# A selective scan with half of its recurrence on TensorE, and operands split one stage earlier

### What is the reference?

```python
# xn: normalized inputs (b, t, c); Bd, C: (b, t, s); a: decay (b, t, s)
h = 0                                              # state (b, s, c)
for t in range(128):
    h = clip(a[:, t, :, None] * h + Bd[:, t, :, None] * xn[:, t, None, :], -CLIP, CLIP)
    y[:, t] = sum_s(C[:, t, s] * h[:, s, :])       # then y + D * xn, gated
```

### What was edited?

In the scan, groups 0 and 1 of the recurrence are grown on TensorE: the decay of a step is put on the diagonal of a 128x128 tile by ScalarE, and an f32 matmul of it with the old state accumulates onto the outer products in PSUM. VectorE clips these two groups straight from PSUM and handles groups 2 and 3 as before. The order of rows of the split operands is by group, so the outer products are made with 64 rows instead of 128, two groups in either half of the rows. `outputs` writes each group to its own 32 columns and 32 PSUM partitions, for 4 steps at a time, and y is turned every 4 steps. xn and Bd are split in the input stage (ScalarE rounds xn, GpSimd the rest) and sent as two parts; Bd of all steps is loaded once, and GpSimd spreads it with one operation of 256 elements per step, signalled step by step.

```diff
 # input stage, ScalarE (keep_xn) and GpSimd
+                        act.activation(xn_high[s][:, :, :], xn[s][:, :, :], ACT.Copy).then_inc(xn_high_ok[s], 1)
                         act.wait_ge(xnT_raw[s], n)
...
+                        pool.tensor_tensor(xn_low[s][:, :, :], xn[s][:, :, :], xn_high[s][:, :, :].bitcast(f32), ALU.subtract).then_inc(xn_low_ok[s], 1)
...
+                        pool.tensor_copy(bd_high[s][:, :, :], bd[s][:, :, :]).then_inc(bd_high_ok[s], 1)
...
+                        pool.tensor_tensor(bd_low[s][:, :, :], bd[s][:, :, :], bd_high[s][:, :, :].bitcast(f32), ALU.subtract).then_inc(bd_low_ok[s], 1)
 # scan, GpSimd
-                    for t in range(HALF):
-                        ins = pool.tensor_tensor(bd_diag[k][:, t, :, :],
-                                                 bd_part[k][:, t, :].unsqueeze(1).to_broadcast([PARTS * B, B, N_STATE]),
-                                                 same_batch[:, :].unsqueeze(2).to_broadcast([PARTS * B, B, N_STATE]), ALU.mult)
+                    for tt in range(HALF):
+                        pool.tensor_tensor(bd_diag[k][:, tt, :, :],
+                                           bd_all[:, bass.ds(c * STEPS + (k * HALF + tt), 1), :].to_broadcast([128, 2 * BG, N_STATE]),
+                                           same_batch[:, :, :].rearrange("p g b -> p (g b)").unsqueeze(2).to_broadcast([128, 2 * BG, N_STATE]),
+                                           ALU.mult).then_inc(bd_ok[k], 1)
 # scan, TensorE
-                        mm = pe.matmul(PS[:, 2 * (j % 2) + g // 2, (g % 2) * DI:(g % 2 + 1) * DI],
-                                       bd_diag[k][:, tt, g * BG:(g + 1) * BG, :].rearrange("p b s -> p (b s)"), x_part[k][:, tt, :],
-                                       start=True, stop=True)
+                    for g in (0, 2, 1, 3):
+                        rows, own_batches = slice(g // 2 * 2 * ROWS, (g // 2 + 1) * 2 * ROWS), slice(g % 2 * BG, (g % 2 + 1) * BG)
+                        mm = pe.matmul(PS[:, bank(j, g), (g % 2) * DI:(g % 2 + 1) * DI], bd_diag[k][rows, tt, own_batches, :].rearrange("p b s -> p (b s)"),
+                                       x_part[k][rows, tt, :].bitcast(f32r), start=(g % 2 == 0), stop=(g == G - 1))
...
+                def grow(c, j):
+                    pe.wait_ge(diag_ok, c * STEPS + (j + 1))
+                    pe.wait_ge(pe_state, c * STEPS + (j + 1))
+                    for g in range(ON_PE):
+                        mm = pe.matmul(PS[:, bank(j, g), (g % 2) * DI:(g % 2 + 1) * DI], diag[:, j % DIAGS, g, :],
+                                       state[(j - 1) % RING][:, g, :], start=False, stop=(g % 2 == 1))
+                    mm.then_inc(pe_grown, 1)
...
-                        mm = pe.matmul(PS[0:WIDE, 4 + 2 * k + g // 2, (g % 2) * DI:(g % 2 + 1) * DI], c_diag[k][:, at:at + WIDE],
-                                       state[j % RING][:, g, :], start=(tt == 0 and g % 2 == 0),
-                                       stop=(tt == HALF - 1 and g % 2 == 1))
+                        mm = pe.matmul(PS[g * WIDE:(g + 1) * WIDE, 4 + n % 2, 0:DI], c_diag[k][:, t, g, tt // QUART, :],
+                                       state[j % RING][:, g, :], start=(t == 0), stop=(t == QUART - 1))
...
+                def step(c, j, first=False, last=False):
+                    grow(c, j)
+                    if j > 0:
+                        outputs(c, j - 1, second=not (first and j - 1 < 2 * QUART))
...
+                    if j % QUART == 2:
...
+                            turn_y(c, at, second=not (first and at < 2))
...
+                        inputs(c + (j + 1) // STEPS, (j + 1) % STEPS)
 # scan, ScalarE
+                    for g in range(ON_PE):
+                        ins = act.activation(diag[:, j % DIAGS, g, :], ident[:, :], ACT.Copy, scale=decay[:, g, bass.ds(c * STEPS + j, 1)])
 # scan, VectorE
-                        for g in range(G):
-                            ins = dve.scalar_tensor_tensor(out=grown[:, g, :], in0=state[(j - 1) % RING][:, g, :],
+                        for g in range(ON_PE, G):
+                            ins = dve.scalar_tensor_tensor(out=grown[:, g - ON_PE, :], in0=state[(j - 1) % RING][:, g, :],
...
-                        dve.tensor_scalar(state[j % RING][:, :, :], grown[:, :, :], CLIP, -CLIP, ALU.min, ALU.max).then_inc(state_ok, 1)
+                        dve.tensor_scalar(state[j % RING][:, 0:ON_PE, :], PS[:, bank(j, 0), :].rearrange("p (g c) -> p g c", g=ON_PE),
+                                          CLIP, -CLIP, ALU.min, ALU.max).then_inc(pe_state, 1)
+                        dve.wait_ge(dve_grown, c * STEPS + (j + 1))
+                        dve.tensor_scalar(state[j % RING][:, ON_PE:G, :], grown[:, :, :], CLIP, -CLIP, ALU.min, ALU.max).then_inc(dve_state, 1)
```

More of the change, by code:

```diff
@@ L1214, in scan_inputs_phase @@
     from contextlib import ExitStack
-    f32 = mybir.dt.float32
+    f32, f32r = mybir.dt.float32, mybir.dt.float32r
     ALU, ACT = mybir.AluOpType, mybir.ActivationFunctionType
@@ L1248, in scan_inputs_phase @@
         xn = per("xn", [S, EB, DI])
+        xn_high, xn_low = ([sb(f"{n}{s}", [S, EB, DI], f32r) for s in range(NS)] for n in ("xn_high", "xn_low"))
+        bd_high, bd_low = ([sb(f"{n}{s}", [S, EB, N_STATE], dt) for s in range(NS)] for n, dt in (("bd_high", f32r), ("bd_low", f32)))
         sq, sums = per("sq", [S, EB, DI]), per("sums", [S, EB])
@@ L1270, in _ @@
                 for s in range(NS):
-                    for sent in (xn_sent, bd_sent, c_sent, ad_sent):
-                        sp.sem_inc(sent[s], 16)
+                    for sent, n in ((xn_sent, 2), (bd_sent, 2), (c_sent, 1), (ad_sent, 1)):
+                        sp.sem_inc(sent[s], 16 * n)
                 sp.wait_ge(cleared, 2)
@@ L1316, in send @@
                         first = (i * NS + s) * EB
-                        sp.wait_ge(xn_ok[s], n)
-                        sp.dma_start(K["xn_d"][bass.ds(first, EB), :, :].rearrange("b t c -> t b c"), xn[s][:, :, :]).then_inc(xn_sent[s], 16)
+                        sp.wait_ge(xn_high_ok[s], n)
+                        sp.dma_start(K["xn_d"][0, bass.ds(first, EB), :, :].rearrange("b t c -> t b c"), xn_high[s][:, :, :].bitcast(f32)).then_inc(xn_sent[s], 16)
+                        sp.wait_ge(xn_low_ok[s], n)
+                        sp.dma_start(K["xn_d"][1, bass.ds(first, EB), :, :].rearrange("b t c -> t b c"), xn_low[s][:, :, :].bitcast(f32)).then_inc(xn_sent[s], 16)
                     for s in pair:
                         first = (i * NS + s) * EB
-                        sp.wait_ge(bd_ok[s], n)
-                        sp.dma_start(K["bd_d"][bass.ds(first, EB), :, :].rearrange("b t s -> t b s"), bd[s][:, :, :]).then_inc(bd_sent[s], 16)
                         sp.wait_ge(proj_ok[s], n)
@@ L1328, in send, with send_bd @@
                                      ad[s][:, :].rearrange("s (b t) -> s b t", b=EB)).then_inc(ad_sent[s], 16)
-                with sp.Fori(0, TURNS) as i:
+                def send_bd(i, pair):
+                    for s in pair:
+                        first = (i * NS + s) * EB
+                        sp.wait_ge(bd_low_ok[s], i + 1)
+                        sp.dma_start(K["bd_d"][0, bass.ds(first, EB), :, :].rearrange("b t s -> t b s"), bd_high[s][:, :, :].bitcast(f32)).then_inc(bd_sent[s], 16)
+                        sp.dma_start(K["bd_d"][1, bass.ds(first, EB), :, :].rearrange("b t s -> t b s"), bd_low[s][:, :, :]).then_inc(bd_sent[s], 16)
+                send(0, EARLY)
+                with sp.Fori(1, TURNS) as i:
+                    send_bd(i - 1, EARLY)
+                    send(i - 1, LATE)
+                    send_bd(i - 1, LATE)
                     send(i, EARLY)
-                    send(i, LATE)
+                send_bd(TURNS - 1, EARLY)
+                send(TURNS - 1, LATE)
+                send_bd(TURNS - 1, LATE)
                 for s in range(NS):
-                    for sent in (xn_sent, bd_sent, c_sent, ad_sent):
-                        sp.wait_ge(sent[s], 16 * (TURNS + 1))
+                    for sent, n in ((xn_sent, 2), (bd_sent, 2), (c_sent, 1), (ad_sent, 1)):
+                        sp.wait_ge(sent[s], 16 * n * (TURNS + 1))
             @block.gpsimd
@@ L1349, in second, with power, split_bd @@
                     for s in pair:
+                        pool.wait_ge(xn_sent[s], 32 * n)
+                        pool.wait_ge(xn_high_ok[s], n)
+                        pool.tensor_tensor(xn_low[s][:, :, :], xn[s][:, :, :], xn_high[s][:, :, :].bitcast(f32), ALU.subtract).then_inc(xn_low_ok[s], 1)
+                def power(n, pair):
+                    for s in pair:
                         pool.wait_ge(norm2_ok[s], n)
                         pool.tensor_tensor(norm[s][:, :], norm2[s][:, :], plus_half[:, :], ALU.pow).then_inc(norm_ok[s], 1)
-                with pool.Fori(0, TURNS) as i:
-                    second(i + 1, EARLY)
-                    second(i + 1, LATE)
```

(254 more changed lines are left out.)

102 lines of the change are left out of this document (23 added, 79 removed).

### What does the profiler show before the change?

How to read it: one execution, slowest core, us unless ns; L and a number is a source line. 1 busy time by engine, 2 the same in 40 slices (tenths; PEclk the granted TensorE clock), 3 DMA queues, 4 the chain that set the end, 5 groups by cost and what they waited for, 6 DMA issues and landing times. The chain is left out here.

```text
span 1785.8 us, 31470 instructions
## 1 busy us (share of the span) xinstructions
PE 1402.6 (79%) x9608; PEld 1020.6 (57%) x9608; DVE 1258.5 (70%) x3241; ACT 714.6 (40%) x2355; POOL 801.7 (45%) x937
## 2 busy tenths in 40 slices
PE   4786877868667899999956673599999997884995
PEld 3665666656535666666644451355555555663774
DVE  3877877878646788888737774698888985443554
ACT  1443434434346677877733332211121111432442
POOL 0442424423311122222113344699999971474663
PEclk9998999989979999999976776799999998897998
DMA  5000000000099950000000113222222203011334
GB/s 175 1 0 0 0 0 0 0 0 0 11 220 208 205 101 0 0 0 0 0 15 26 29 30 82 59 50 50 50 50 50 50 0 98 25 46 52 93 85 154
DMA packets 113858, 89.88 MB, mean 50 GB/s; under 512 B 15078, under 2 KB 105066, under 8 KB 111490
## 3 DMA queue, kind: packets, MB, share of 16 engines
q1 hardware_dynamic: 109250, 80.61, 20.5%
q0 software_dynamic: 4544, 8.47, 1.5%
HBM read 43.63 MB, written 46.33 MB: 50 GB/s over the span
## 5 line engine op out<-in xcount | busy, mean ns | idle before, releaser
L1750 PE MATMUL PS<-x3T,c_diag 128*64 128x256 f32 x1024 | 249.2, 387 | 0.0
L1831 DVE SCALAR_TENSOR_TENSOR grown<-x3T,decay_now,PS 128x256 f32<-128x256 f32 x512 | 211.9, 476 | 40.7 <-PE PS L1735 29.8
L428 POOL TENSOR_TENSOR scored<-lifted,is_type 128x512 f32<-128x512 f32 x64 | 81.4, 1272 | 300.4 <-ACT lifted L362 300.4
L1750 PEld LDWEIGHTS PS<-x3T,c_diag 128*64 128x64 f32 x1024 | 130.4, 137 | 78.3 <-issue 1.1
L1664 POOL TENSOR_TENSOR bd_diag<-bd_part,same_batch 128x512 fp32r<-128x512 f32 x128 | 157.6, 1264 | 1.3
L939 ACT ACTIVATE weight<-PS,head_nmax 128x128 f32<-128x128 f32 x512 | 144.8, 384 | 17.2 <-DVE head_nmax L1072 17.1
L1735 PE MATMUL PS<-x_part,bd_diag 128*128 128x256 f32 x512 | 95.2, 309 | 36.6 <-POOL bd_diag L1664 35.7
L369 ACT ACTIVATE prob<-logit,neg_max 128x128 f32<-128x128 f32 x128 | 50.0, 393 | 174.7 <-DVE neg_max L482 174.7
L303 PE MATMUL PS<-ident,ac 128*128 128x128 f32 x512 | 72.1, 292 | 58.4 <-ACT v_tok L354 58.4
L1782 ACT ACTIVATE x_part<-x_in 128x2048 fp32r<-128x2048 f32 x16 | 30.6, 1912 | 214.4 <-PE PS L1735 194.6
L1735 PEld LDWEIGHTS PS<-x_part,bd_diag 128*128 128x128 f32 x512 | 69.4, 191 | 80.3 <-issue 56.9
(11 more groups left out here) (340 smaller groups left out, 3631.1 us busy)
## 6 DMA issues: line engine op xcount, KB each, us to landing
rows_d<-no_row SPq DMA_DIRECT2D x7, 3640.0 KB, 43.6
x_in<-xn_d SPq DMA_DIRECT2D x64, 256.0 KB, 4.0
xnT<-rows_d SPq DMA_DIRECT2D x78, 65.0 KB, 1.9
xn_d<-xn SPq DMA_DIRECT2D x16, 256.0 KB, 2.1
gateT<-y_d SPq DMA_DIRECT2D x16, 256.0 KB, 5.6
rows_d<-no_row SPq DMA_DIRECT2D x1, 3705.0 KB, 43.5
xT<-in_xT SPq DMA_DIRECT2D x1, 2048.0 KB, 9.4
mask<-in_mask SPq DMA_DIRECT2D x1, 2048.0 KB, 18.4
```

Of the source, the lines that this page charges most:

```text
L428: pool.tensor_tensor(scored[s][:, :, 0:2, :], lifted[s][:, :, :, :], is_type[s][:, :, 0:2, :], ALU.mult)\
L1750: mm = pe.matmul(PS[0:WIDE, 4 + 2 * k + g // 2, (g % 2) * DI:(g % 2 + 1) * DI], c_diag[k][:, at:at + WIDE], state[j % RING][:, g, :], star ...
L1831: ins = dve.scalar_tensor_tensor(out=grown[:, g, :], in0=state[(j - 1) % RING][:, g, :], scalar=decay_now[k][:, g, tt:tt + 1], in1=PS[:, 2 ...
```

### How fast was the old version?

| what | value |
|---|---|
| median of 3 runs | 1790.28 us (1787.7 to 1793.22) |
| the profiled execution, its time and its span | 1787.52 us, 1785.8 us |
| span from 1200 to 1300 us, inside the scan: PE, DVE, ACT, POOL busy | 94.0, 89.4, 19.0, 95.3 of 100 us |
| granted TensorE clock in that stretch | 1.00 |
| span from 1000 to 1060 us, inside the input stage: PE, DVE, ACT, POOL busy | 42.5, 45.9, 22.2, 23.3 of 60 us |
| granted TensorE clock in that stretch | 0.73 |

### What happened to the run time?

The edit cost 0.65% of the run time.

The changed kernel took 1801.62 us as the median of 6 runs (1795.28 to 1806.1), against 1789.37 us before (1787.7 to 1793.22, 6 runs). The ratio is 1.0065, with a 95% interval of 1.0049 to 1.0082: slower by 0.65%. The profiled execution took 1804.12 us with a span of 1802.4 us.

A forecast was written before the change was run, and what follows sets the result against it. TensorE was to stay the scan's bound at 2.0 to 2.4 us a step, taken as 2.3. From 1790 us, minus 59 (loop), minus 8 (earlier start), plus 12 (input stage), gave 1735 us, range 1700 to 1785.

The forecast's parts named there:

- a loop 59 us shorter: Scan loop: 128 steps at 2.3 us instead of 2.76, 294 us instead of 353, saving 59 us.
- a scan that starts 8 us sooner: Start of the scan: steps released one by one, not after 9.5 us between first spread and first addition; saves 8 us.
- an input stage 12 us longer: Input stage: 16 more GpSimd operations of 1.28 us, 20 us, plus ScalarE's copies; 12 us counted, engines being partly idle.
- The bound of the loop: Scan loop: TensorE stays the bound, VectorE close behind at some 2.0 us with waits; 2.3 us a step taken.
- The sum on TensorE: Scan step: growth matmuls 0.97 us, outputs 0.54, inputs 0.37 to 0.74, turning y 0.15; sum 2.0 to 2.4 us.
- The danger that was named: Scan: output matmuls not overlapping cost TensorE 3.8 us a step, scan 486 us, kernel about 1925 us; chance of slower 0.09.
- the 67 us that were forecast: Scan: loop saving of 59 us together with a start some 8 us sooner.

### Why was the prediction wrong?

The forecast was 1735 us, from a loop 59 us shorter, a scan that starts 8 us sooner and an input stage 12 us longer. Measured was 1801.62 us, against 1789.37 before.

With the two outermost dimensions of these loads exchanged, so that 8 sequences come first, and nothing else but the matching order of rows, the kernel took 1739.22 us. That is 62.4 us less than the changed kernel (some 66 when each is set against runs of the kernel before made beside it) and 4 us from the forecast. That it lies so near is partly luck: the loop then gained 7 us more than forecast, the start of the scan 6.5 us less, and the input stage cost 6 us more.
- The Trainium skill, DMA: Bandwidth & Descriptors, states the rule in its section "Why a DMA increments its semaphore by 16 and not by 1": a transfer is split over the largest number of engines, at most 16, that divides the slowest dimension larger than 1 on both sides. Its "Rules for kernel authors" name a leading broadcast of c copies as a case. By that rule, as an estimate, these loads get 2 engines, and 8 after the exchange. The traces agree as a mean of the 16 engines: a share of 0.12 to 0.13 before the exchange (2 of 16 is 0.125), and 0.49 after it while only these loads were in line (8 of 16 is 0.5). Over the whole 18 us it was 0.56, with other loads at the end. Which engines they were no view shows.
- **The step that failed: the new loads of xn and Bd were priced at nothing.** It shows first in "the scan should start some 8 us sooner". That step priced the release of the scan's steps one by one and gave no price to the loads in front of them, whose access pattern the change rewrites (a half of xn is 1.05 MB in both kernels, so the bytes give no sign of it). Measured, the start went from 32.3 to 56.2 us: VectorE sat idle 44.5 us until `skip`, a load of 256 numbers issued behind 16 of the slow loads, had landed, and only then made what the first step needs. With the exchange the start is 30.8 us, 1.5 us better than before, so most of the 8 us did not come even then.
- **The bound of the loop was missed for the same reason.** TensorE was to stay the bound at about 2.3 us a step. In the changed kernel the transfers set the pace: the 8 steps of a half need 1.05 MB of xn, 20.2 us at 52 GB/s, and took 20.6 us, 2.58 us a step. TensorE waited 34 us for xn in the loop, and its granted clock was 0.97 from 1200 to 1300 us, against none and 1.00 with the exchange; what the clock cost was not measured apart. With the exchange a step took 2.24 us and the loop 65.8 us less than before, where 59 was forecast.
- **The sum on TensorE was right.** The forecast added up TensorE's work in a step to 2.0 to 2.4 us. In a stretch at full granted clock (1.00, the 2.4 GHz level) two growth matmuls took 1.13 us (forecast 0.97), four outputs 0.64 (0.54), four inputs 0.50 (0.37 to 0.74), the turn of y 0.44 us every four steps, 0.11 a step (0.15), and a step without the turn 2.06 us. The clip of 512 elements from PSUM took 0.69 us, forecast 0.6. The danger that was named, output matmuls of one step that do not overlap, did not occur.
- **The input stage was under-sized: 12 us forecast, 17.8 measured.** The forecast counted 20 us of GpSimd work, 16 more operations, and took part of it to fall into idle time. It named no operation that runs beside them. VectorE's first convolution tap, 128x256 elements in SBUF, took 405 ns at best and 1138 ns in the mean with these subtractions beside it, 807 in the mean before. With the subtraction cut to one column in 256 the mean is 816 ns, the stage 160.7 us instead of 176.3, and the kernel took 1788.47 us.
- The Trainium skill, SBUF — State Buffer, section "SBUF: two separate sides", calls the port pair that VectorE and GpSimd share an exclusive lock, held for a whole instruction. The trace agrees in size: the slowest first tap took 1442 ns, 1037 ns above its best, which is less than one subtraction (1267 to 1328 ns). Which operation held which is not in the rows.

So the new scan, loop and start together, was worth the 67 us that were forecast once its loads ran on, and the change lost it in two places beside the scan's arithmetic: 62 to 66 us in the loads, 13 to 15 us in a subtraction moved next to VectorE's work. Without both, at 1719.65 us, the kernel is 4% faster than before (0.955 to 0.965), though that run leaves out most of the low part of xn.

### What carries over to other kernels?

A load's price is not its bytes alone: when a change rewrites an access pattern, look at the outermost size on both sides, and in the trace at the DMA share in the stretch where something waits, not at the page's mean. When work moves from one stage to another, price it by what runs beside it there; an engine that is half idle is not free if its operations slow down a neighbour. And a loop that gets faster needs its inputs faster: divide the bytes of one pass by the measured rate of its loads, and set that beside the engines' sums.

### What did the runs show of the hardware?

Four f32 matmuls in separate groups of 32 columns took 0.64 us, where four of 64 columns on the same 64 PSUM partitions took 1.94 us before. Four f32r matmuls over 64 rows, two in either half of the rows, took 0.50 us against 0.74 us over 128 rows.

Slow loads delay the ones that stand behind them on the same queue: `skip`, a load of 256 numbers behind 16 loads that kept the DMA engines at a share of 0.12, took 11.0 us to issue and 24.8 us to land; with 8 sequences outermost in the loads ahead of it, it took 0.5 and 7.0 us.
